# Two sets of PSUM banks in the first pass of the quantised layer, and a constant set in nine pieces

**Trace summary.** How to read it: one execution, slowest core, us unless ns; L and a number is a source line. 1 busy time by engine, 2 the same in 40 slices (tenths; PEclk the granted TensorE clock), 3 DMA queues, 4 the chain that set the end, 5 groups by cost and what they waited for, 6 DMA issues and landing times. The chain is left out here.

```text
span 2541.7 us, 37062 instructions
## 1 busy us (share of the span) xinstructions
PE 2215.7 (87%) x12204; PEld 1406.8 (55%) x12204; DVE 1580.6 (62%) x2775; ACT 1303.4 (51%) x1650; POOL 1254.1 (49%) x1035
## 2 busy tenths in 40 slices
PE   3466767369999999999999999999959999999994
PEld 2122222246666667666666667666627666666642
DVE  3478676235565566655665566554424577999988
ACT  0121221026666656666665666666512477777784
POOL 0123312225555555555555555554424587988952
PEclk9988888569999999999999999999965699999997
DMA  2355352401112211222112211210021111333335
GB/s 64 76 135 120 78 128 51 98 1 39 28 34 54 56 34 37 53 56 53 31 40 53 56 34 37 53 34 18 14 71 39 37 37 53 105 95 99 96 93 174
DMA packets 60495, 156.51 MB, mean 62 GB/s; under 512 B 12309, under 2 KB 53850, under 8 KB 53978
## 3 DMA queue, kind: packets, MB, share of 16 engines
q1 hardware_dynamic: 60314, 154.21, 23.3%
HBM read 96.98 MB, written 57.19 MB: 61 GB/s over the span
## 5 line engine op out<-in xcount | busy, mean ns | idle before, releaser
L866 POOL TENSOR_TENSOR root<-var,consts 112x4 f32<-112x4 f32 x112 | 114.0, 1018 | 380.4 <-DVE var L1034 380.4
L1190 PE MATMUL hid_ps<-mid_y,up 98*128 98x448 f32 x672 | 284.1, 559 | 9.0 <-DVE mid_y L1016 6.2
L1251 PE MATMUL yz_ps<-h,down 128*97 128x448 f32 x672 | 274.4, 544 | 1.0 <-DVE x L1040 0.9
L870 POOL TENSOR_TENSOR lo<-sq,hi 97x448 bf16<-97x448 f32 x112 | 115.9, 1035 | 202.8 <-ACT hi L925 202.8
L930 ACT ACTIVATE sq<-x 97x448 f32<-97x448 f32 x112 | 64.7, 577 | 274.7 <-DVE x L1068 274.7
L1474 DVE TENSOR_REDUCE g_top<-g_pre_ps 128x1 f32<-128x1344 f32 x105 | 163.5, 1557 | 67.3 <-PE g_pre_ps L1502 67.2
L1391 POOL TENSOR_TENSOR g_root<-g_var,consts 112x4 f32<-112x4 f32 x105 | 194.9, 1857 | 5.1 <-DVE g_var L1464 5.1
L1093 PEld LDWEIGHTS x_ps<-consts,root 112*97 112x97 f32 x1344 | 167.6, 166 | 49.6 <-issue 45.1
L914 ACT ACTIVATE h<-hid_ps 128x1344 f32<-128x1344 f32 x112 | 144.6, 1291 | 96.5 <-PE hid_ps L1190 95.7
L1381 POOL TENSOR_SCALAR g_h_cut<-g_h 128x448 f32<-128x448 f32 x105 | 144.9, 1380 | 96.8 <-ACT g_h L1422 94.3
L1093 PE MATMUL x_ps<-consts,root 112*97 112x112 f32 x1344 | 187.5, 262 | 3.5 <-POOL root L884 2.9
(11 more groups left out here) (249 smaller groups left out, 5535.2 us busy)
## 6 DMA issues: line engine op xcount, KB each, us to landing
p_x<-in_x SPq DMA_DIRECT2D x48, 392.0 KB, 11.7
xc<-conv_stream SPq DMA_DIRECT2D x16, 1176.0 KB
xin<-in_x SPq DMA_DIRECT2D x16, 1176.0 KB
ffn_stream<-x SPq DMA_DIRECT2D x105, 168.0 KB
g_x<-ffn_stream SPq DMA_DIRECT2D x105, 168.0 KB
g_xf<-ffn_stream SPq DMA_DIRECT2D x105, 168.0 KB, 2.7
out<-g_o SPq DMA_DIRECT2D x105, 168.0 KB, 2.5
conv_stream<-p_conv SPq DMA_DIRECT2D x32, 392.0 KB
```

The costliest lines, as they stand in the source:

```text
L870: tt(lo2[:, :], sq2[:, :], hi2[:, :], ALU.subtract).then_inc(n2_lo, 1)
L1190: last = mm(hid_ps[:, m, 0:T], up[:, 128 * m:128 * m + 128], y2[0:CX, :], start=True, stop=True)
L1251: last = mm(y_ps[0:CM, 0:T], down[:, m, :], h[:, m, :], start=(m == 0), stop=(m == HB - 1))
```

**Old kernel.**

| what | value |
|---|---|
| median of 3 runs | 2540.72 us (2540.24 to 2545.21) |
| the profiled execution's own time | 2543.48 us |
| its span | 2541.7 us |
| TensorE busy | 2215.7 us (87%) |
| VectorE / ScalarE / GpSimd busy | 1580.6 / 1303.4 / 1254.1 us |
| granted TensorE clock 1930 to 1990 us | 0.50 |
| granted TensorE clock 2020 to 2100 us | 1.00 |
| GpSimd, 1912 to 2002 us: inverse root / `g_y_lo` | 1008 / 1033 ns each |

**Task.**

```python
def _quantize_activations_groupwise(x):
    n = x.shape[0]
    gs = n // NUM_GROUPS
    xq = jnp.zeros_like(x)
    for g in range(NUM_GROUPS):
        ag = x[g * gs:(g + 1) * gs]
        gamma = jnp.max(jnp.abs(ag))
        xq = xq.at[g * gs:(g + 1) * gs].set(jnp.clip(ag * QB / (gamma + EPS), -QB + EPS, QB - EPS))
    return xq

def _bitlinear(x, W, b):
    Wb = _binarize_weights_groupwise(W)
    y = jnp.einsum('btc,oc->bto', x, Wb) + b
    return _quantize_activations_groupwise(y)

h = _bitlinear(x, W1, b1)
h = jax.nn.gelu(h, approximate=False)
out = _bitlinear(h, W2, b2)

# around it
t = t + _L1_ffn_ref(_ln_t(t), L1_ffn_W1, L1_ffn_b1, L1_ffn_W2, L1_ffn_b2)
```

**Change tried.** In the first 21 tiles the first pass writes odd tiles to `g_hid_ps` and even ones to `g_pre_ps`, and a product then waits for the reduction of the tile two before it instead of the one before it. The ones are set three tiles at a time, in the first nine slots, by GpSimd; VectorE and TensorE no longer wait for them, and ScalarE does so for each of the first 26 tiles alone.

```diff
+    HEAD = P2 - 4
+    ONES = 3
...
+        def first_ps(n):
+
+            return hid_ps if n < HEAD and n % 2 else pre_ps
+
...
-                nc.gpsimd.memset(y_hi[C:128, :, :], 1.0).then_inc(ones_set, 1)
-                pool.wait_ge(ones_set, 1)
                 for s in SLOTS:
+                    if ONES * s < QR:
+                        wait(pool, n_pw, s - 1)
+                        nc.gpsimd.memset(y_hi[C:128, ONES * s:min(ONES * s + ONES, QR), :], 1.0).then_inc(ones_set, 1)
+                        pool.wait_ge(ones_set, s + 1)
...
             def _(act):
                 ac = nc.scalar.activation
-                act.wait_ge(ones_set, 1)
...
                         wait(act, s_hid, n - QR + 1)
+                        if n < QR:
+                            act.wait_ge(ones_set, n // ONES + 1)
                         ac(y_hi[0:CM, n % QR, :], y[n % YR][:, :], ACT.Copy).then_inc(s_yhi, 1)
...
-                dve.wait_ge(ones_set, 1)
...
-                        reduce(top1[:, (n // GT) % 2, n % GT:n % GT + 1], pre_ps[:, :, 0:T], axis=AX.XY, op=ALU.max,
+                        reduce(top1[:, (n // GT) % 2, n % GT:n % GT + 1], first_ps(n)[:, :, 0:T], axis=AX.XY, op=ALU.max,
                                apply_absolute_value=True).then_inc(s_top1, 1)
...
-                pe.wait_ge(ones_set, 1)
...
-                        wait(pe, s_top1, n)
-                        product1(pre_ps, n).then_inc(s_pre, 1)
+                        wait(pe, s_top1, n - 1 if n < HEAD else n)
+                        product1(first_ps(n), n).then_inc(s_pre, 1)
```

**Outcome.** Change in run time: -0.22%.

The kernel with the change takes 2537.34 us (median of 14 runs, 2532.16 to 2542.08); the kernel before, timed beside it, 2541.77 us (14 runs, 2539.41 to 2547.26). The ratio is 0.9978, with a 95% interval of 0.9968 to 0.9987: 5.6 us faster, between 3.3 and 8.1.

What follows compares the result with a forecast made beforehand. The prediction took TensorE to bound the first pass and set the pace from there to the end. It summed 2540.7 - 6.5 (earlier start) - 0.2 (second banks) = 2534.0 us, range 2530.5 to 2536.5.

Steps and rivals of the forecast that it cites:

- The first square starts 6.5 us earlier, when the first load lands: Start of the last stage: ScalarE's first square, released by the first load, begins near 1897.7 instead of 1904.19 us.
- The other eight pieces fit into GpSimd's idle time: First pass: later pieces of the ones bring GpSimd to 3.2 us in a 4.32 us slot, holding no one up.
- The way named for a slower end: Eight later pieces stand in the chain to the product, 9 us against 6.5 gained: 2543.2 us; chance of slower 0.04.
- The second set of banks brings next to nothing: First pass alone, 21 slots: reduction hidden behind TensorE; at most 0.02 us a slot, 0.4 in all, 0.2 counted.
- The clock stays at 0.50 in the first pass: First pass: TensorE's granted clock stays at 0.50, since its work per slot stays as it is.
- The earlier start is kept to the end: After the first pass: TensorE sets the pace to the end, so the 6.5 us should be kept, giving 2534.0 us.
- A moving rise of the clock: A rise of the clock that moves by a microsecond or two, named as what may take from the gain.

**Why the prediction came out as it did.**

The cause of the gain is the start of the last stage. GpSimd set the ones in one piece, and since ScalarE waited for all of them, the first square began only 9.84 us after the stage's first instruction. Now it waits for no ones, only for its load, and begins after 2.66 us; the stage's first product comes 11.2 us after the stage's first instruction instead of 18.5. That is 7.3 us. With the ones in pieces but without the second set of banks the kernel took 2537.12 us, a ratio of 0.9979 to before; with both it was 0.9978.

The change both splits the clear and moves the waits to the first use, and no run tells the two apart. An estimate from the trace: in the kernel after, GpSimd begins its first inverse root 5.3 us after the first piece; behind a clear of 9.8 us in one piece it would come some 4.5 us later, so moving the waits alone would keep about 2.8 of the 7.3 us.

Point by point:

- *The first square starts 6.5 us earlier, when the first load lands.* Right in mechanism, a little small: it starts 7.2 us earlier. The load was expected about 3 us after its issue, from a median landing of 2.7 us of other loads; it was used 2.37 us after.
- *The other eight pieces fit into GpSimd's idle time.* Right. They take 1.21 us each (estimated 1.13), the last, of two tiles, 0.84, and the first product comes 8.5 us after the first square in the kernel after, 8.7 before. The way named for a slower end, the pieces standing in the chain to the product, did not come about.
- *The second set of banks brings next to nothing, since TensorE bounds the first pass and hides the reduction.* Right. With the second set of banks added and the ones still in one piece the kernel took 2541.9 us against 2541.73 (ratio 0.9996, 0.9987 to 1.0005), the products stood 4.32 us apart, as before, and from the stage's first instruction to the second pass it was 112.32 us as against 112.33. So the banks bought about 0.01 us where the forecast gave them 0.2. The reduction runs while TensorE makes the narrow products for the next tiles. The Trainium skill, page TensorE: Matmul & The Clock Gate, section HAM oscillation — how this bites in real kernels, tells of a matmul kernel, its loop reordered so that TensorE's clock stays up, in which PSUM double-buffering gave no further gain; the unchanged 4.32 us agree.
- *The clock stays at 0.50 in the first pass.* Right: 0.50 from 1930 to 1990 us before, after, and with only the second set of banks added.
- *The earlier start is kept to the end, so 2534.0 us.* This is the step that was off in size. The forecast was a ratio of 2534.0 / 2540.72 = 0.9974; measured were 0.9978, 0.9979 with the pieces but one set of banks, and 0.9981 when the full change was timed again: 5.6, 5.3 and 4.8 us of the 7.3 at the start. That the sum comes so near is in part luck: its term for the start was 0.8 us too small, and it counted nothing for what is lost behind it. The median of 2537.34 lies above the top of the range, 2536.5, in a series in which the kernel before also took 1 us more than the 2540.72 started from; by the ratio it would be 2535.1 on that. A moving rise of the clock was named as what could take a microsecond or two. One trace showed 6.2: TensorE was at 1.2 GHz for 39.8 us of the second pass as against 27.1 before, and of a lead of 7.9 us 1.7 were left. The reason given for keeping the start, that TensorE sets the pace to the end, holds in part only. In the kernel before, TensorE and VectorE are both shown as busy for all of 2140 to 2200 us, and in the last 61 us TensorE is busy for 28.9 and VectorE for 50.5. Yet this end passed a shift on: from the second pass's last product to the last instruction it was 34.4 to 34.6 us in all six traces.

That the earlier start must bring these 39.8 us has fallen: the same program in another execution had 27.8 us of lower clock, and with the pieces but one set of banks it was 24.2. Nor is a fixed share of a shift given back: with the clear done four times over, the stage's first product came 29.6 us later and the kernel ended 33.0 us later (ratio 1.0130, 1.0115 to 1.0146). The same page of the Trainium skill, section Part 1: The HAM clock gate (the "warmup" mystery), says of the slow matmuls at a start that their number is "run-variable"; the traces agree, with a clock that reached 1.00 19.3 us after the second pass began in one trace and 3.7 us after it in another of the same program.

What stays open is why the mean over executions falls about 2 us short of 7.3. The intervals of the full change and of the pieces with one set of banks reach 7.3 (8.1 and 7.6 us at their ends), that of the second timing just does not (7.1). The three traces with the early start have 30.6 us of lower clock on average and the three others 24.7; half of the difference, 3.0 us, would be of the right size, but the 24.2 to 39.8 us of the first overlap the 22.1 to 27.1 of the others, and three traces each do not settle it. The granted clock recorded with each run points the same way. From span and mean clock (twice the span times what the clock lacks of 1.00), the 27 runs of the kernel before had 410.7 us at the lower level on average. Without the 7.3 us of waiting, which fell at a clock of 0.50, 403.4 would be left; the 36 runs with the early start had 406.6. Half of these 3.2 us is 1.6, near what is missing, with a standard error of 0.7. In the four runs with the later start it was 446.5 us where 440.3 would be due, and they, too, ended some 3 us later than the shift alone. So the loss is probably lower clock, but these clocks are rounded to a thousandth (5 us) and count the earlier stages too. Why it came out higher after a start moved either way is not shown.

**What to carry to other kernels.**

A constant that is set in one long piece at the start of a stage costs time if the first work waits for all of it, even though the first tile needs only a small part: set it tile by tile and let each user wait for its own part, and the wait falls to the first load (here from 9.84 to 2.66 us). Before adding buffers, compare the distance between starts of the engine's own work with and without the wait in question: in the kernel before, the wide product began 1.38 us after the narrow ones both where no reduction was outstanding (1911.49 to 1912.87) and where one was (1920.13 to 1921.51), and that told that the second set of banks was worth nothing. When an effect is of a few microseconds, one profiled pair can mislead: read the gain at the place where it is made, and the clock between there and the end.

**What the runs showed of the hardware.**

TensorE was shown as busy without a gap for 60 us, at a granted clock of 0.50 throughout (1930 to 1990 us, in three kernels); it went to 1.00 only in the second pass, where more wide products stand between the narrow ones. That this is what raises it no run here tests. How long after the second pass began it did so differed between two executions of one program by over 15 us (19.3 and 3.7), and each microsecond at the lower level cost up to half a microsecond: between these two executions 12.0 us of it went with 4.7 us of the second pass.
